# Audio layer (low pass, attention, feed-forward): the second bias in the rounding pass, taps copied by two engines, a new order of loads and work

## What was changed

The bias matmul at the end of each down-projection is gone; its place as the last of the accumulation is taken by the last product with w2. b2 is transposed to one column per half and added in the rounding pass: by VectorE in one instruction (plus b2, plus the constant) for groups 0 to 4 and 7, by ScalarE in two passes for groups 5 and 6. The matrix of the low pass is built with one comparison for all taps ahead of their landing, and the taps are copied by ScalarE (first half of the partitions) and VectorE. The loads of the opening wait for other landings. The filler matmuls (`keep_busy`) have other counts and places, and the orders on all engines change. The last two groups' stores are split between two queues.

```diff
@@ sync: loads and stores
-                for j in range(BLOCKS):
+                for j in range(BLOCKS // 2 if e.n == NG - 2 else BLOCKS):
...
             load_half(0)
+            sp.wait_ge(h0_in, 16)
+            sp.dma_start(wqkv_raw[:, 0:2 * DC, :], wqkv_v[:, 0:2 * DC, :]).then_inc(qkv_in, 16)
             sp.wait_ge(x_lead[0], 16 * BLOCKS // 2)
-            sp.dma_start(wqkv_raw[:, 0:2 * DC, :], wqkv_v[:, 0:2 * DC, :]).then_inc(qkv_in, 16)
+            load_half(1)
             sp.wait_ge(x_rest[0], 16 * BLOCKS // 2)
-            load_half(1)
+            sp.dma_start(wqkv_raw[:, 2 * DC:3 * DC, :], wqkv_v[:, 2 * DC:3 * DC, :]).then_inc(wv_in, 16)
             sp.wait_ge(qkv_in, 16)
-            sp.dma_start(wqkv_raw[:, 2 * DC:3 * DC, :], wqkv_v[:, 2 * DC:3 * DC, :]).then_inc(wv_in, 16)
-            sp.wait_ge(x_lead[1], 16 * BLOCKS // 2)
             sp.dma_start(w1_raw, w1.rearrange("(c p) f -> p c f", p=P)).then_inc(w1_in, 16)
...
-            store_columns(last, 0, range(BLOCKS))
-            store_columns(last, 1, range(BLOCKS // 2))
+            for d in range(DC):
+                store_columns(last, d, range(BLOCKS // 2))
@@ scalar
+            act.wait_ge(h0_in, 16)
+            copy(own_taps[0:SIDE, :], taps[0:SIDE, 0:OWN]).then_inc(first_own, 1)
...
                 copy(b1_q[:, :], psC[:, 1, 0:FC], QUANT).then_inc(b1_made, 1)
+                copy(b2_q[:, :], psC[:, 1, FC:FC + DC]).then_inc(b1_made, 1)
...
             def round_out(e, d):
...
-                nc.scalar.activation(rounded_t[:, d, :].rearrange("p (k l) -> p k l", l=LANE)[:, :, 0:BLOCK],
-                                     psB[:, d, 0:COLS].rearrange("p (k l) -> p k l", l=BLOCK),
-                                     ACT.Identity, bias=round_q[:, 0:1]).then_inc(q_ready, 1)
+                nc.scalar.activation(dst, psB[:, d, 0:COLS].rearrange("p (k l) -> p k l", l=BLOCK), ACT.Identity,
+                                     bias=b2_q[:, d:d + 1]).then_inc(biased, 1)
+                act.wait_ge(biased, DC * (e.n - NG + 3) + d + 1)
+                nc.scalar.activation(dst, dst, ACT.Identity, bias=round_q[:, 0:1]).then_inc(q_ready, 1)
@@ vector
+            nc.vector.tensor_tensor(first_placed, column_of.unsqueeze(1).broadcast_to(by_column),
+                                    number_of.unsqueeze(2).broadcast_to(by_column),
+                                    ALU.is_equal).then_inc(band_steps, 1)
             dve.wait_ge(h0_in, 16)
-            for side in range(2):
-                rows = slice(side * SIDE, side * SIDE + MID)
-                nc.vector.tensor_copy(own_taps[rows, :], taps[rows, side * OWN:(side + 1) * OWN]
-                                      ).then_inc(band_steps, 1)
-            dve.wait_ge(band_steps, 6)
-            for k in range(OWN):
-                last = nc.vector.tensor_scalar(first_placed[:, k, :], column_of, number_of[:, k:k + 1],
-                                               own_taps[:, k:k + 1], ALU.is_equal, ALU.mult)
-            last.then_inc(band_steps, 1)
+            nc.vector.tensor_copy(own_taps[SIDE:P, :], taps[SIDE:P, OWN:TAPS]).then_inc(second_own, 1)
...
+            nc.vector.tensor_tensor(first_placed, first_placed, own_taps.unsqueeze(2).broadcast_to(by_column),
+                                    ALU.mult).then_inc(band_steps, 1)
...
+            def round_out(e, d):
+                dve.wait_ge(fo_done, DC * e.n + d + 1)
+                after(dve, ot_done, e.n)
+                nc.vector.tensor_scalar(rounded_t[:, d, :].rearrange("p (k l) -> p k l", l=LANE)[:, :, 0:BLOCK],
+                                        psB[:, d, 0:COLS].rearrange("p (k l) -> p k l", l=BLOCK), b2_q[:, d:d + 1],
+                                        ROUND_Q, ALU.add, ALU.add).then_inc(q_ready, 1)
...
             def iteration(k):
...
+                lines(e, 1)
+                moments_of(n, 0, y[:, n.par, :, :], y_ready)
+                segments(k, 0)
+                remainders(e, 1)
                 inverse_sums(f)
-                lines(e, 1)
-                segments(k, 0)
-                moments_of(n, 0, y[:, n.par, :, :], y_ready)
                 residual(f)
-                remainders(e, 1)
                 moments_of(f, 1, h1[:, f.ring, :, :], h1_ready)
+                rests(k, 0)
+                round_out(e, 0)
+                round_out(e, 1)
                 slopes(k, 0)
-                rests(k, 0)
-                rises(k, 0)
                 normalize(f)
                 split_x1(n)
+                finish(e)
                 segments(k, 1)
                 split_x2(f)
+                rises(k, 0)
                 lines(k, 0)
-                finish(e)
                 rests(k, 1)
                 remainders(k, 0)
@@ tensor
             def down(e, d, q):
...
                 if stop == FC:
-                    nc.tensor.matmul(dst, b2_parts[:, d * P:(d + 1) * P], ones[:, :],
-                                     start=False, stop=True).then_inc(fo_done, 1)
+                    last.then_inc(fo_done, 1)
...
-                keep_busy(psC[:, 0, 0:COLS], 13)
+                keep_busy(psC[:, 0, 0:COLS], 16)
                 lowpass_matrix()
                 transposed_b1()
+                keep_busy(psA[:, 0:2, :].rearrange("p b d -> p (b d)")[:, 0:COLS], 3)
                 half_low_pass(0)
-                pe.wait_ge(lowpass_made, 1)
-                keep_busy(psC[:, 0, 0:COLS], 2)
+                keep_busy(psH[:, 1, 0:COLS], 2)
+                keep_busy(psB[:, 0, 0:COLS], 3)
                 product_qk()
...
             def iteration(k):
...
+                pe.wait_ge(h1_ready, k.n + 1)
+                after(pe, fin_ready, k.n - 1)
+                low_pass(n)
                 pe.wait_ge(k_ready, FC * (k.n - 1) + 7)
                 up_chunk(k, 0)
-                pe.wait_ge(k_ready, FC * (k.n - 1) + 8)
-                up_chunk(k, 1)
                 pe.wait_ge(t_ready, k.n + 2)
                 scores(f)
+                pe.wait_ge(k_ready, FC * (k.n - 1) + 8)
+                up_chunk(k, 1)
+                pe.wait_ge(v_ready, k.n + 2)
+                down(e, 0, 0)
...
```

More of the change, by code:

```diff
@@ L329, in _ @@
         def _(pool):
+            nc.gpsimd.iota(number_of[:, :], [[1, OWN]], base=0, channel_multiplier=2,
+                           allow_small_or_imprecise_dtypes=True).then_inc(offsets_made, 1)
+            nc.gpsimd.iota(lane_offset[:, :], [[-2, LANE]], base=0, channel_multiplier=1,
+                           allow_small_or_imprecise_dtypes=True)
             nc.gpsimd.iota(tap_number[:, :], [[1, TAPS]], base=0, channel_multiplier=0,
[L332 to L335, removed]
                            allow_small_or_imprecise_dtypes=True)
@@ L397, in opening @@
                 half_inverse_std(1, 1)
+                copy_wv_high()
                 inverse_std(g2, 0)
@@ L586, in w2_part, with store_last_blocks @@
                 copy(w2_h[:, c, :], w2_raw[:, c, :]).then_inc(w2_high, 1)
-            def store_last_columns(e):
-                act.wait_ge(fin_ready, e.n + DC)
-                d = slice((DC - 1) * P, DC * P)
+            def store_last_blocks(e):
+                act.wait_ge(fin_ready, e.n)
+                before = (e.n - 1) % RING
                 for j in range(BLOCKS // 2, BLOCKS):
-                    act.dma_start(out_v[e.n, BLOCK * j:BLOCK * j + out_rows[j], :, d],
-                                  h1[LANE * j:LANE * j + out_rows[j], e.ring, :, d]).then_inc(stored[e.ring], 16)
+                    act.dma_start(out_v[e.n - 1, BLOCK * j:BLOCK * j + out_rows[j], :, :],
+                                  h1[LANE * j:LANE * j + out_rows[j], before, :, :]).then_inc(stored[before], 16)
+                for d in range(DC):
+                    act.wait_ge(fin_ready, e.n + 1 + d)
+                    cols = slice(d * P, (d + 1) * P)
+                    for j in range(BLOCKS // 2, BLOCKS):
+                        act.dma_start(out_v[e.n, BLOCK * j:BLOCK * j + out_rows[j], :, cols],
+                                      h1[LANE * j:LANE * j + out_rows[j], e.ring, :, cols]).then_inc(stored[e.ring], 16)
             def opening():
@@ L604, in opening @@
                 half_t(0)
+                w1_part(0)
                 half_x1(1)
-                w1_part(0)
+                w1_part(1)
                 half_softmax(0)
                 half_t(1)
+                half_v(0)
                 half_p(0)
-                half_v(0)
-                w1_part(1)
                 half_softmax(1)
                 copy_y(g1, tokens_H)
+                half_v(1)
                 half_p(1)
-                half_v(1)
                 square_w1()
@@ L622, in opening @@
                 x1_whole(g1)
+                w2_part(0)
                 copy_y(g2)
+                w2_part(1)
                 quantize(g0, 0)
-                w2_part(1)
                 copy_t(g1)
+                softmax(g1)
+                copy_v(g1)
+                copy_p(g1)
                 quantize(g0, 1)
```

(118 more changed lines are left out.)

170 lines of the change are left out of this document (77 added, 93 removed).

## The computation

```python
def reference(x, h0, W_qkv, w1, b1, w2, b2):       # x: (32, 375, 256), out: (32, 99, 256)
    h = low_pass(low_pass(x, h0), h0)              # 8 taps, stride 2, over the tokens
    q, k, v = split(layernorm(h) @ W_qkv.T)
    h = h + softmax(q @ k.T / 16) @ v
    u = round256(layernorm(h) @ w1 + b1)           # float2fix: multiples of 2**-8
    g = round256(pwlin_gelu(u))                    # 33 points, linear between them
    return h + round256(g @ w2 + b2)
```

## The kernel as it stood

| | before |
|---|---|
| time, median of 3 | 269.51 us (268.90 to 269.81) |
| profiled execution: time, span | 269.81 us, 268.0 us |
| TensorE busy | 248.4 us (93%) |
| VectorE busy | 213.4 us (80%) |
| ScalarE busy | 209.3 us (78%) |
| GpSimd busy | 41.3 us (15%) |
| mean granted TensorE clock | 0.986 |
| chain that ended last | PE 74%, DVE 10%, ACT 8%, issue 3% |

### Profiler output for the unedited kernel

One profiled execution on the slowest core, in us unless ns is written; L12 is line 12 of the kernel. 1 busy time (PEld: TensorE's weight loads), 2 busy tenths in 40 slices (PEclk: granted clock), 3 DMA queues, 4 the chain that ended last, 5 costly groups with the idle time before them and its releaser, 6 DMA issues.

```text
span 268.0 us, 4286 instructions
## 1 busy us (share of the span) xinstructions
PE 248.4 (93%) x1533; PEld 222.6 (83%) x1533; DVE 213.4 (80%) x364; ACT 209.3 (78%) x307; POOL 41.3 (15%) x68
## 2 busy tenths in 40 slices
PE   5899769989999999999999999999999999999781
PEld 5566339978889997999799979999799998988780
DVE  6535785388999969998699959996899798999932
ACT  1147588896899869986999699988998898788530
POOL 5040312020006000420024002400060004000000
PEclk9599999999999999999999999999999999999999
DMA  5889738100063023601190018101000200002012
GB/s 144 246 274 311 205 106 253 35 0 2 0 196 90 1 61 100 187 4 49 25 272 2 14 50 263 23 0 61 4 0 4 61 0 2 0 0 63 0 47 74
DMA packets 21530, 21.63 MB, mean 81 GB/s; under 512 B 1038, under 2 KB 21252, under 8 KB 21509
## 3 DMA queue, kind: packets, MB, share of 16 engines
q1 hardware_dynamic: 21274, 21.24, 27.9%
q10 hardware_dynamic: 235, 0.11, 0.2%
HBM read 18.10 MB, written 3.24 MB: 80 GB/s over the span
## 4 chain that ended last, share of the span: by engine, by line
PE 74%; DVE 10%; ACT 8%; issue 3%; DMA 1%; POOLq 1%; POOL 0%; DVEq 0%; ACTq 0%
PE psH L1161 20%; PE psB L1246 13%; PE psB L1161 7%; PE psC L1161 6%; PE psC L1215 5%; PE psA L1182 4%; PE psA L1229 4%; PE psC L1191 2%; PE psB L1191 2%; ACT gl_h L414 2%; PE psA L1261 2%; DVE g L956 1%; DVE seg L963 1%; PE psC L1222 1%; ACT kq L501 1%
## 5 line engine op out<-in xcount | busy, mean ns | idle before, releaser
L1246 PE MATMUL psB<-gl_h,w_h 128*128 128x400 f32 x128 | 45.8, 358 | 2.7 <-ACT gl_h L414 2.7
L1161 PE MATMUL psH<-x_h,w_h 128*128 128x400 f32 x128 | 46.5, 364 | 1.6 <-ACT kq L501 1.5
L1161 PE MATMUL psH<-x_h,w_l 128*128 128x400 f32 x128 | 44.1, 344 | 0.0
L1246 PE MATMUL psB<-gl_h,w_l 128*128 128x400 f32 x128 | 44.0, 344 | 0.0
L1161 PE MATMUL psH<-x_l,w_h 128*128 128x400 f32 x128 | 43.9, 343 | 0.0
L501 ACT ACTIVATE kq<-psH,b_q 128x400 int32<-128x400 f32 x64 | 37.3, 594 | 4.4 <-PE psH L1161 3.1
L367 POOL TENSOR_TENSOR vareps<-moments,eps 128x4 f32<-128x4 f32 x14 | 11.6, 831 | 161.6 <-DVE moments L887 161.6
L1161 PEld LDWEIGHTS psH<-x_h,w_h 128*128 128x128 f32 x128 | 24.0, 188 | 7.9 <-issue 5.0
L956 DVE SCALAR_TENSOR_TENSOR g<-kq,g 128x1600 f32<-128x1600 int32 x16 | 29.2, 1825 | 0.5
L963 DVE SCALAR_TENSOR_TENSOR seg<-g 128x1600 int32<-128x1600 f32 x16 | 29.0, 1814 | 0.1
L949 DVE TENSOR_TENSOR g<-g 128x1600 f32<-128x1600 f32 x16 | 29.0, 1811 | 0.0
(11 more groups left out here) (154 smaller groups left out, 524.2 us busy)
## 6 DMA issues: line engine op xcount, KB each, us to landing
xs<-in_x SPq DMA_DIRECT2D x14, 512.0 KB, 5.7
xs<-in_x SPq DMA_DIRECT2D x7, 448.0 KB, 4.1
xs<-in_x SPq DMA_DIRECT2D x7, 384.0 KB, 7.4
out<-h SPq DMA_DIRECT2D x21, 100.0 KB
g<-in_L_ffn_w SPq DMA_DIRECT2D x2, 1024.0 KB, 7.5
xs<-in_x SPq DMA_DIRECT2D x4, 256.0 KB, 4.6
out<-h SPq DMA_DIRECT2D x7, 96.0 KB
seg<-in_L_attn_W_qkv SPq DMA_DIRECT2D x1, 512.0 KB, 3.8
```

Of the source, the lines that this page charges most:

```text
L1161: last = nc.tensor.matmul(dst, lhs(a, c), rhs(b, c), start=(n == 0), stop=(n == len(terms) - 1))
L1246: nc.tensor.matmul(dst, w[:, c, d * P:(d + 1) * P], gl_h[:, c, :], start=(c == 0 and w is w2_h), stop=False)
```

## Timing with the edit

Faster: a run takes 1.4% less time than it did.

| | before | after |
|---|---|---|
| time, median of 4 | 269.66 us (268.90 to 271.09) | 266.56 us (265.42 to 266.93) |
| ratio | | 0.9863, 95% interval 0.9831 to 0.9896 |
| profiled execution: time, span | 269.81 us, 268.0 us | 266.80 us, 265.0 us |
| TensorE, VectorE, ScalarE busy | 248.4, 213.4, 209.3 us | 245.6, 219.3, 206.4 us |

The kernel is faster by 3.1 us in the medians; by the ratio and its interval it is 2.8 to 4.6 us. The spans of the two profiled executions are compared at four marks that both traces have: the first matmul for the values in the loop's first iteration (which ends the opening), the same matmul of the closing, the end of the last VectorE instruction, and the end of the span.

What follows compares the result with a forecast made beforehand. The prediction took TensorE to bound the kernel in its steady stretch. Its terms, -2.7 us for the bias matmuls, -1.8 for the opening and 0 for the closing, took 269.5 to 265.0 us; it said 265.2, range 262.2 to 268.7.

Steps and rivals of the forecast that it cites:

- TensorE sets the time in the loop: Loop: TensorE busy all 30 us from 120 to 150 us; VectorE, at 26.07, has room for some 1.1 us per group.
- Sixteen bias matmuls: Ends of the down-projections: removing them saves 0.18 us each, all but a couple where TensorE sets the time; about -2.7 us.
- The taps about 1 us earlier: Opening: first real matmul about 1 us earlier, clock may stay at 2.4 GHz, 3.12 us weight product could halve; -1.8 us.
- The closing: 0: Closing: four more ScalarE passes of 0.6 us, mostly in idle time; splitting the last stores gives some back; 0.
- VectorE becomes the limit, 271 us: Loop and closing: 0.6 us more in each of five iterations, 1 us lost in closing, no opening gain; slower, chance 0.11.

## Afterwards

### Why the prediction came out: right in sum, with two sizes off and one term missed

The main cause of the 3.1 us is the opening: it is 2.8 us shorter, because TensorE now gets its taps and its data earlier and its matmuls there run at 2.4 instead of 1.2 GHz (the first weight product took 1.89 instead of 3.32 us). The loop adds 1.6 us through the missing bias matmuls. The closing, up to the last addition, adds 1.0 us; finishing group 5 last, with its addition of 1.22 us out of VectorE's chain, is worth more than all of that (1.65 us). The last stores take 2.4 us of it back in the profiled execution. The prediction gave 265.2 us with a range of 262.2 to 268.7; measured were 266.56 us, ratio 0.9863 (0.9831 to 0.9896). That the sum came so near is in part luck: the bias matmuls gave about 1 us less than forecast and the opening 1 us more.

- *TensorE sets the time in the loop, and stays the limit when VectorE takes over the rounding.* Right. With a matmul of zeros put back at the end of each down-projection an iteration grew by 0.36 us, twice the 0.18 that was read from the chain. VectorE's rounding cost 635 ns instead of the estimated 500 to 600, 1.27 us per group, and VectorE was still busy for only 25.4 of 28 us, with no idle time of TensorE in the loop's middle.
- *Sixteen bias matmuls, nearly all where TensorE sets the time, -2.7 us.* The price of one was right, the number of those that count was not. The loop holds ten, and it became 1.6 us shorter. The other six lie in the closing, where ScalarE and VectorE set much of the time: all sixteen put back cost 1.95 us up to the last addition, only about 0.2 of it in the closing. The chain of waits before the change showed the closing as a succession of quantization, GELU and segment steps, so this could be read. That leaves about 0.8 us of the closing's gain to the new order. With group 5's last rounding, transposes and addition put back into the middle of the closing, the last addition ended 1.65 us later, so finishing it last gave more than the whole 1.0 us, and something else in the closing cost some 0.9 us; the four more passes on ScalarE (0.60 and 0.64 us each) are the obvious candidates, which no run singled out.
- *The taps about 1 us earlier, the clock may stay up, the weight product could halve, in all -1.8 us.* The mechanism was right, the term was mis-sized: -2.8 us. The low-pass matrix began 0.73 us earlier, where about 1 was forecast, and the weight product fell from 3.32 to 1.89 us. The prediction counted three more filler matmuls; the change adds nine ahead of the weight product. With the old number of fillers and all else new, the loop began 1.9 us later, with the product back at 3.32 us. With the old waits of the loads and all else new, it began 3.0 us later: TensorE waited 1.72 us for the second half of x, and lost its rate once more further on. The new fillers alone, in the kernel before, showed no gain (ratio 0.9978, 0.9954 to 1.0002). In the timed executions the old fillers cost 0.5 us in the median, within the noise, and the old waits 2.0 us. No run took back the new order of the other engines in the opening, or the taps alone. The parts don't add up, since an idle time may cost the rate of the matmuls behind it (behind the same 1.12 us the low pass of group 2 took 1.92 us in one kernel and 3.41 in another); a sum of single gains was the wrong model for this stretch.
- *The closing: 0, as the split of the last stores gives back what the additional passes cost.* This is the step that failed: it left out where group 5's stores would go. Up to the last addition the closing was 1.0 us shorter, and behind it 2.4 us longer, +1.4 in all in the profiled execution. Three other kernels with the same closing stores had 5.9 to 6.2 us behind the last addition in place of 7.15, against 4.8 before, so a common cost is 1.1 to 1.4 us, and the closing as a whole then loses only a few tenths. The diff moved the last addition of group 5 behind all other work of VectorE, so that its 0.4 MB were stored from 252 us instead of 243, right in front of groups 6 and 7. The three groups, 1.2 MB, went out at 111 to 128 GB/s, and the last group's stores queued behind them. Without group 5's stores the stretch behind the last addition fell from 7.15 to 4.7 us and the kernel took 264.48 us, ratio 0.9789 (0.9748 to 0.9831). With group 5 stored early again and all stores in place, it was 4.3 us. The split over two queues, on which the prediction counted, did not keep the last stores free: both queues' issues were held up alike, by up to 1.2 and 1.3 us. No run undid the split, so what it is worth by itself is not shown. The page "DMA: Bandwidth & Descriptors" of the Trainium skill, section "Issuing engines are not separate DMA queues", says that transfers run on the same 16 DMA engines whichever engine starts them; the trace agrees, in that the issues of both queues took 0.65 us in the median with the backlog and 0.3 without it.
- *VectorE becomes the limit, 271 us* (the way to the other side). It did not happen: the loop became shorter. Its sum holds only with the 2.7 us of the bias matmuls taken off; with TensorE no longer the limit they would have been worth nothing, and 269.5 + 3.0 + 1.0 is 273.5 us.

What stays open: with group 5's last addition moved back ahead, the profiled execution was 1.2 us shorter than the changed kernel's, but the median of the timed ones, 267.80 us, was not below its 266.56. Open is also why the same closing stores took 5.9 to 7.15 us behind the last addition in different executions.

### What to carry to other kernels

Where work is moved to the very end to clear a critical chain, ask what its output does to the last stores: a store that once left behind computation now stands in front of the one that ends the kernel, and the price is at most its bytes over the store rate (0.4 MB at 120 GB/s would be 3.3 us; 1.1 to 2.4 us were seen here). At the start, where TensorE idles and its clock can fall, changes of loads, fillers and preparation can't be priced one by one; ask for each remaining idle time whether the matmuls behind it run at full rate. And count a removed matmul only in the stretches where TensorE ends the waits.

### What the runs showed of the hardware

- The recorded clock can miss a fall. With the old number of fillers the granted clock reads 1.00 from 8 to 16 us, while eight matmuls of 128x256 took 3.32 us, as they do at a recorded 0.50 before, and 1.89 at a recorded 1.00. The length of a known matmul is the safer witness.
- Idle times of the same length have different ends. Behind 0.9 us of idle time the four matmuls of the column norms took 1.08 us in the kernel before and 1.86 in the same kernel with new fillers (granted clock 0.61 from 32 to 34 us). The first sixteen fillers, too, lasted between 4.49 and 5.70 us in six kernels that all start them at 1.34 us.
- Stores in pieces of 25 and 24 partitions ran at 111 to 128 GB/s from 254 to 262 us of the changed kernel, where the loads of its opening ran at 303 and 310 GB/s (8 to 16 and 16 to 24 us); the DMA share of the 16 engines was 0.40 to 0.53 during the stores and 1.01 to 1.10 during the loads. The page "DMA: Bandwidth & Descriptors" of the Trainium skill, section "Why a DMA increments its semaphore by 16 and not by 1", says that a transfer runs on the largest number of engines up to 16 that divides the outermost size on both of its sides. By estimate that would be five for 25 rows and twelve for 24; five of 16 alone would be a share of 0.31, less than the 0.40 to 0.53 measured, so the trace doesn't confirm it, and no run here varied the number of rows.
- A store's issue on a queue is quick (0.3 us) while little is under way, and takes up to 1.3 us behind a backlog, on both issuing queues at once.
